# An adapter and clustered-FFN kernel: the first opening load in two pieces of 128 KB, with ten warm-up products for thirteen

**Trace summary.** One profiled execution on the slowest core, in us unless ns is written; L12 is line 12 of the kernel. 1 busy time (PEld: TensorE's weight loads), 2 busy tenths in 40 slices (PEclk: granted clock), 3 DMA queues, 4 the chain that ended last, 5 costly groups with the idle time before them and its releaser, 6 DMA issues.

```text
span 330.5 us, 4588 instructions
## 1 busy us (share of the span) xinstructions
PE 325.5 (98%) x1738; PEld 285.9 (87%) x1738; DVE 263.8 (80%) x478; ACT 135.7 (41%) x231; POOL 0.6 (0%) x7
## 2 busy tenths in 40 slices
PE   7999999999999999999999999999999999999996
PEld 5888888999999999999888888888888888888886
DVE  4847868167999999898998989589397594997995
ACT  4824745236655664773632323133133331231310
POOL 0000000000000000000000000000000000000000
PEclk9999999999999999999999999999999999999999
DMA  7975700354644554452822373705408136060113
GB/s 229 413 221 197 278 4 0 124 161 143 204 122 153 180 163 156 145 155 85 314 90 106 123 259 118 252 13 210 174 12 298 71 136 235 11 243 14 63 63 130
DMA packets 19527, 50.15 MB, mean 152 GB/s; under 512 B 6064, under 2 KB 7344, under 8 KB 19504
## 3 DMA queue, kind: packets, MB, share of 16 engines
q1 hardware_dynamic: 15280, 48.80, 42.0%
q10 hardware_dynamic: 4224, 1.05, 1.4%
HBM read 40.41 MB, written 9.44 MB: 151 GB/s over the span
## 4 chain that ended last, share of the span: by engine, by line
PE 97%; DMA 1%; DVE 0%; ACT 0%; SPq 0%; issue 0%
PE ps L1133 26%; PE ps L1134 26%; PE ps L1135 26%; PE ps L1232 8%; PE ps L1143 6%; PE ps L1234 4%; DMA vw_raw<-in_vw 1%; PE ps L1148 1%; PE ps L1242 1%; PE ps L1244 0%; DVE nat L1126 0%; ACT vt_hi L454 0%; SPq L369 0%; PE ps L1295 0%; PE ps L1290 0%
## 5 line engine op out<-in xcount | busy, mean ns | idle before, releaser
L1133 PE MATMUL ps<-vt_hi,w_hi 128*128 128x288 f32 (+1 forms) x184 | 58.7, 319 | 0.0
L1135 PE MATMUL ps<-vt_hi,w_lo 128*128 128x288 f32 (+1 forms) x184 | 58.0, 315 | 0.0
L1134 PE MATMUL ps<-vt_lo,w_hi 128*128 128x288 f32 (+1 forms) x184 | 58.0, 315 | 0.0
L454 ACT ACTIVATE u<-ps 128x512 f32<-128x512 f32 x31 | 18.5, 598 | 82.8 <-PE ps L1135 54.4
L1134 PE MATMUL ps<-gop_lo,sl_s_hi 128*128 128x512 f32 x128 | 49.8, 389 | 0.0
L1232 PE MATMUL ps<-aw,xt_hi 128*128 128x400 f32 x128 | 38.3, 360 | 0.0
L1133 PE MATMUL ps<-gop_hi_t,sl_s_hi 128*128 128x512 f32 x96 | 37.4, 390 | 0.0
L1135 PE MATMUL ps<-gop_hi_t,sl_s_lo 128*128 128x512 f32 x96 | 37.3, 389 | 0.0
L1134 PEld LDWEIGHTS ps<-vt_lo,w_hi 128*128 128x128 f32 x184 | 34.6, 188 | 1.6
L1133 PEld LDWEIGHTS ps<-vt_hi,w_hi 128*128 128x128 f32 x184 | 34.5, 188 | 1.6
L1135 PEld LDWEIGHTS ps<-vt_hi,w_lo 128*128 128x128 f32 x184 | 34.5, 188 | 1.5
(11 more groups left out here) (155 smaller groups left out, 650.8 us busy)
## 6 DMA issues: line engine op xcount, KB each, us to landing
xt_raw<-in_xt SPq DMA_DIRECT2D x32, 512.0 KB, 3.6
nat<-in_x SPq DMA_DIRECT2D x16, 512.0 KB, 4.1
out<-nat SPq DMA_DIRECT2D x15, 512.0 KB, 2.9
w_raw<-in_w SPq DMA_DIRECT2D x7, 512.0 KB, 3.2
wraw<-in_w SPq DMA_DIRECT2D x5, 512.0 KB, 4.2
vt_raw<-in_v SPq DMA_DIRECT2D x4, 576.0 KB, 5.5
vt_raw<-in_v SPq DMA_DIRECT2D x2, 512.0 KB, 7.2
wq_raw<-in_wq SPq DMA_DIRECT2D x2, 512.0 KB, 7.8
```

The source lines that it names most:

```text
L454: return nc.scalar.activation(dst, src, ACT.Copy)
L1133: nc.tensor.matmul(dst, l_hi, r_hi, start=start, stop=False, skip_group_check=True)
L1134: nc.tensor.matmul(dst, l_hi, r_lo, start=False, stop=False, skip_group_check=True)
L1135: return nc.tensor.matmul(dst, l_lo, r_hi, start=False, stop=stop, skip_group_check=True)
```

**Timings so far.**

| | before |
|---|---|
| median of 3 runs | 331.38 us (331.17 to 332.01) |
| profiled execution | 332.28 us, its span 330.5 us |
| TensorE busy | 325.5 us, 98% of the span |
| VectorE, ScalarE busy | 263.8 us (80%), 135.7 us (41%) |
| mean DMA rate | 152 GB/s over the span |
| chain of waits | TensorE 97%, DMA 1% |
| granted TensorE clock | 1.00 |

**Reference program.**

```python
# x: 8 x 256 x 1024; W, V: 1024 x 1024; cent: 64 x 1024; A: 8 experts x 16 x 1024; B: 8 x 1024 x 16
logits = x @ Wr.T + 5.0 * one_hot(ids)
gates  = scatter(softmax(top_k(logits, 2)))
c      = x @ W.T + 2.0 * einsum('bter,bte,eor->bto', einsum('btd,erd->bter', x, A), gates, B)
dots   = softmax(c @ cent.T / 0.1)
hits   = dots > 0.01
out    = where(any(hits, 1)[:, None] & any(hits, 0)[assignments][None, :], c @ V.T + bias, 0)
return x + out
```

**Modification.** The load `vw[0]` is now issued as two loads of 128 KB. The first has the first 128 columns of V and the first block of W's columns, the second the next 128 of each; the layout in device memory is rearranged so that each is contiguous in a partition's row. A semaphore of its own (`vw_begun`) tells of the first. TensorE makes its first plain float32 product on it, with 128 columns of V, the next 128 columns when the second has landed, and then the second block of W with all 256 columns of V. `vw[1]` stays one load of 256 KB and is issued third. The splits of the first half wait for both of its loads and read V and W as two strips of 128 columns. Ten warm-up products run instead of thirteen.

```diff
-WARM_UP = 13
+WARM_UP = 10
...
+        def vw_first(q):
+
+            return vw_raw[:, 0, q, :]
+
+        def opened(h, k):
+
+            if h == 1:
+                return vw_raw[:, 1, k, :].rearrange("p (q f) -> p q f", q=2)
+            return vw_raw[:, 0, :, k * P:(k + 1) * P]
+
+        def in_two(tile):
+            return tile.rearrange("p (q f) -> p q f", q=2)
...
-            for h in range(2):
-                sp.dma_start(vw_raw[:, h, :, :].rearrange("p k f -> p (k f)"), vw[h]).then_inc(vw_landed[h], 16)
+            sp.dma_start(vw_first(0), vw[0, :, 0:2 * P]).then_inc(vw_begun, 16)
+            sp.dma_start(vw_first(1), vw[0, :, 2 * P:4 * P]).then_inc(vw_landed[0], 16)
+            sp.dma_start(vw_raw[:, 1, :, :].rearrange("p k f -> p (k f)"), vw[1]).then_inc(vw_landed[1], 16)
...
             for h in range(2):
+                if h == 0:
+                    act.wait_ge(vw_begun, 16)
                 act.wait_ge(vw_landed[h], 16)
-                copy(vt1_hi[:, 0, half(h)], vw_raw[:, h, 0, :]).then_inc(v1_hi, 1)
+                copy(in_two(vt1_hi[:, 0, half(h)]), opened(h, 0)).then_inc(v1_hi, 1)
...
             for h in range(2):
+                if h == 0:
+                    dve.wait_ge(vw_begun, 16)
                 dve.wait_ge(vw_landed[h], 16)
-                nc.vector.tensor_copy(wq_hi[:, 0, half(h)], vw_raw[:, h, 1, :]).then_inc(wq_half_hi, 1)
+                nc.vector.tensor_copy(in_two(wq_hi[:, 0, half(h)]), opened(h, 1)).then_inc(wq_half_hi, 1)
                 dve.wait_ge(v1_hi, h + 1)
-                rest(vt1_lo[:, 0, half(h)], vw_raw[:, h, 0, :], vt1_hi[:, 0, half(h)]).then_inc(v1_split, 1)
+                rest(in_two(vt1_lo[:, 0, half(h)]), opened(h, 0), in_two(vt1_hi[:, 0, half(h)])).then_inc(v1_split, 1)
                 dve.wait_ge(wq_half_hi, h + 1)
-                rest(wq_lo[:, 0, half(h)], vw_raw[:, h, 1, :], wq_hi[:, 0, half(h)]).then_inc(wq_split, 1)
+                rest(in_two(wq_lo[:, 0, half(h)]), opened(h, 1), in_two(wq_hi[:, 0, half(h)])).then_inc(wq_split, 1)
...
             full = slice(0, HALF)
+            pe.wait_ge(vw_begun, 16)
+            nc.tensor.matmul(ps[:, bank_of(0), 0:P], vw_first(0)[:, P:2 * P], vw_first(0)[:, 0:P],
+                             start=True, stop=False, skip_group_check=True)
             pe.wait_ge(vw_landed[0], 16)
-            for m in range(2):
-                nc.tensor.matmul(ps[:, bank_of(m), half(0)], vw_raw[:, 0, 1, m * P:(m + 1) * P], vw_raw[:, 0, 0, :],
-                                 start=True, stop=False, skip_group_check=True)
+            nc.tensor.matmul(ps[:, bank_of(0), P:2 * P], vw_first(0)[:, P:2 * P], vw_first(1)[:, 0:P],
+                             start=False, stop=False, skip_group_check=True)
+            nc.tensor.matmul(in_two(ps[:, bank_of(1), half(0)]), vw_first(1)[:, P:2 * P], opened(0, 0),
+                             start=True, stop=False, skip_group_check=True)
...
-    vw = np.stack([np.concatenate([v1[:, 0, h], wq[:, 0, h]], 1) for h in (slice(0, QUARTER), slice(QUARTER, HALF))])
+    parts = ([slice(0, P), slice(P, 2 * P)], [slice(QUARTER, HALF)])
+    vw = np.stack([np.concatenate([a[:, 0, q] for q in of for a in (v1, wq)], 1) for of in parts])
```

More of the change, by code:

```diff
@@ L189, in adaln_ffn_kernel @@
         vw_landed = [sem(f"vw_landed{h}") for h in range(2)]
+        vw_begun = sem("vw_begun")
         wq_landed = [sem(f"wq_landed{p}") for p in range(1, len(STEPS))]
```

**After the run.** Change in run time: +0.37%.

| | before | after |
|---|---|---|
| median | 331.17 us (13 runs, 330.90 to 332.13) | 332.23 us (13 runs, 332.08 to 333.97) |
| ratio | | 1.0037, 95% interval 1.0024 to 1.0050 |
| profiled execution, its span | 332.28 us, 330.5 us | 333.48 us, 331.7 us |

The kernel became slower by about 0.4%; the ratio in the table is estimated from all executions, and that of the two medians is 1.0032. The times of the changed kernel fall into two groups: nine of the thirteen executions took 332.08 to 332.68 us, four took 333.48 to 333.97 us, and none lies between. The kernel before had none over 332.13 us. The profiled execution of the changed kernel is one of the second group, so its trace shows more than the median does.

The account below looks back on a forecast made before the run. It took the last opening load's transfer, which TensorE awaits before its split products, as the bound. Earlier start 0, later issue +0.2 us: 331.4 + 0.2 = 331.6 us, range 330.9 to 332.5 us.

Parts of the forecast that it names:

- the split copies keep their elements: On ScalarE and the other splitting engines: the copies of the first half handle as many elements as before, adding no time.
- strongest way to a slower kernel: On TensorE: a gap after ten warm-up products delays its full rate, split products run at half rate, about 333.9 us; unlikely.
- the idle 1.50 us: TensorE's wait from 4.60 us to its first split product at 6.11 us, said to have done its clock no harm.
- The gain that leads nowhere: At TensorE's start: beginning perhaps at 3.0 us instead of 3.5 us is swallowed by the later idle stretch, gain 0.
- The term of the landing: Opening load now third: issue 0.43 us later moves the end by +0.43 us or 0; half taken, +0.2 us.

**Why the prediction held its range and missed the cause.**

I had forecast 331.6 us, no change beyond 0.3%, with a range of 330.9 to 332.5 us. The median came out at 332.23 us, inside the range, but the kernel was slower by 0.37% (interval 0.24% to 0.50%), and by a cause that was not in the sum. That the range held is luck: the sum started from 331.38 us, the median of three executions, and added 0.2 us, while the kernel before took 331.17 us over thirteen executions and the change added 1.06 us.

**The main cause: a table load that moved behind the data.** With a second semaphore to wait for ahead of ScalarE's first copy, one of the two waits became an instruction of its own in front of the table load, and the table load, 1.28 us, moved behind the landing of the second piece: from 0.74 us to 3.31 us. In the kernel before, with nothing else changed, the same shift alone raised the median from 331.17 us to 332.24 us (ratio 1.0032, 1.0021 to 1.0044); the change raised it from 331.17 us to 332.23 us. With the table load at the head again and thirteen warm-up products, the rest of the change took 331.58 us against 331.55 us (1.0001, 0.9991 to 1.0010). The cost is less than the 1.28 us of the load, since part of it falls where TensorE would wait for data anyway. With the table load late and thirteen warm-up products the median was 332.2 us in both series of executions (332.19 and 332.24 us), while the kernel before took 331.55 us in the first and 331.17 us in the second; so the shift cost 0.6 us in the first and 1.07 us in the second. The step of the prediction that failed is "the split copies keep their elements": true of the copies, but nothing was asked about what stands ahead of the first one. The Trainium skill, "ScalarE: Activation LUTs", "Step-by-step: what each stage is for" (under "Table-load gate"), says that the compiler puts the table load right before the activation that needs it, and "What ACT_TABLE_LOAD costs" gives about 1283 ns for the load; the trace agrees with both, at 1.28 us and directly ahead of the copy.

**The second cause: the full rate of TensorE, later in some executions.** The prediction named this as its strongest way to a slower kernel, held it unlikely, and gave 333.9 us for it. The mechanism is there. The changed kernel had 4 of 13 executions at 333.48 to 333.97 us and, run again, 6 of 12 at 333.57 us and more; the trace of one shows weight loads of the split products at 330 ns instead of 188 ns. All three traces of the upper group have this (329 to 331 ns), none of the five others. Over all kernels with ten warm-up products 16 of 49 executions took 333.0 us or more; with thirteen it was 1 of 97. So the fewer warm-up products are what lets it in. With the load in two it was 14 of 37 executions and with the load whole 2 of 12, and of those two there is no trace. Its price is about 333.7 - 332.2 = 1.5 us, below the 2.3 us that I had priced. I had let the whole stretch of the split products, 2.34 us, take twice as long. In the traces with a late table load, block 1 starts 3.92 and 4.18 us after the first split product at the lower rate and 2.57 and 2.56 us at the full rate, 1.35 to 1.62 us apart; at the full rate 0.33 us of this is a wait for VectorE. "Unlikely" was the wrong word for one execution in three. The reason that I gave, that the idle 1.50 us did no harm, was of a stretch that came after the rate had risen. The Trainium skill, "TensorE: Matmul & The Clock Gate", "Part 1: The HAM clock gate", says that the point at which the rate doubles differs between runs of one kernel, by ±500 ns. The two groups of one kernel agree that it differs, but not by how much: the full rate came by 3.6 to 4.4 us in five traces and only between 8.8 and 10.5 us in the other three. In the median of the first 13 executions this cause has next to no share, since its four were a minority there (the other nine have a median of 332.20 us); in the second series it lifted the median to 333.03 us.

**The gain that leads nowhere.** I had said that an earlier begin of TensorE is swallowed by its wait for the last opening load. That held: TensorE began at 2.96 us instead of 3.50 us, and with both causes removed the kernel was as fast as before.

**The term of the landing.** I had put the load that is now third at +0.2 us for its later issue. It can't be read from single traces. The same load landed at 5.53 us in the profiled execution of the kernel before and by 4.10 us in one with ten warm-up products; with the load in two it landed near 4.4, 4.5, 4.8, 5.0 and 5.4 us in five traces. The comparison with both causes removed gives +0.03 us with an interval of -0.3 to +0.3 us, so +0.2 us is neither shown nor ruled out.

**What the single profile hid.** The profiled execution of the kernel before took 332.28 us, 0.9 us over its median of 331.38 us, because its second load landed late. The prediction treated its 1.50 us of idle time as typical. In an execution like that a late table load would cost next to nothing, since the copies would be waiting for data: block 1 began at 8.29 us there, and at 8.16 us in the trace with the table load late and an early landing. In the typical one the data is there sooner and ScalarE is not. The median executions of the kernel before, 331.17 and 331.55 us, are 1.1 and 0.7 us faster than the profiled one, whose load landed at 5.53 us; so I estimate the landing there at about 4.4 and 4.8 us. In the fastest execution with a trace it was 4.1 us. This is also why I first read the trace of the changed kernel wrongly: there the third load landed within 0.02 us of the end of ScalarE's first copy, so the table load seemed free, and I took the clock for the main cause. Thirteen warm-up products in the changed kernel left the median at 332.19 us and ended that theory.

What stays open: whether it is the shorter string of warm-up products or the gap of 0.38 to 0.52 us between them and the first weight load on data that puts off the full rate. No run separates the two. Nor does the pair do it every time: in the trace with the load whole and ten warm-up products TensorE also waited 0.38 us for its first data, and the full rate was there by 4.4 us. What made the one slow execution among those with thirteen, 334.13 us, has no trace either.

**What to carry to other kernels.**

An added wait can change more than the instruction that it is written for: look where the table load stands in ScalarE's order afterwards, and give it an instruction without waits at the head of the stream if its first real one waits for data. Before a wait of a profiled execution is taken as slack, compare that execution's own time with the median; where it is the slow one, its idle time is not there in most executions. Warm-up products are judged by many executions and not by one trace, because too few of them show as a second group of times and not as a shift of all.

**What the runs showed of the hardware.**

The landing of one early load of 256 KB moved by 1.4 us between executions (4.10 and 5.53 us, order of loads the same), which is more than the change to that order could bring, 0.43 us for one issue. It fits the spread of the kernel before, whose executions took 330.82 to 332.26 us in one series. With the table load late, the spread shrank to 332.16 to 332.60 us: the fixed work behind the first load hides the variation, and costs what it hides.

TensorE's full rate did not come at one time. The durations of the weight loads on data show it: in the kernel before the first took 230 ns at 3.43 us and the next 192 ns at 3.6 us; with thirteen warm-up products, the load in two and the early table load they took 323 ns at 4.1 us and 222 ns at 4.4 us; in the profiled execution of the changed kernel 330 ns still at 8.8 us and 233 ns at 9.23 us. The granted clock reads 1.00 over all these stretches. The three rows, in this order, give min/median/max in ns:

```profile
L1156 PEld LDWEIGHTS ps<-vw_raw x4: 190/191/230, 3.4 to 4.0; 128*128 128x128 f32 x4
```

```profile
L1180 PEld LDWEIGHTS ps<-vw_raw x2: 222/272/323, 4.1 to 4.4; 128*128 128x128 f32 x2
```

```profile
L1162 PEld LDWEIGHTS ps<-vt_hi,wq_hi x2: 188/210/233, 9.2 to 9.5; 128*128 128x128 f32 x2
```
